# A two-network graph kernel: the last 704 destinations of the second network summed from gathered rows

### Which function is being tuned?

```python
etypes = jnp.argmax(edge_feat, axis=1)
src, dst = (edge_index[0], edge_index[1])
h = node_feat
for _ in range(N_STEPS):
    trans = jnp.einsum('nd,tod->tno', h, W_edge) + b_edge[:, None, :]
    msg = trans[etypes, src]
    a = jax.ops.segment_sum(msg, dst, num_segments=N)
    h = _gru_cell(a, h, W_ih, W_hh, b_ih, b_hh)
```

### Which lines change?

Destinations 2432 to 3135 (704 of them, units 38 to 48) no longer have typed counts: for these units the build makes only the untyped fifth, and nothing is stored to memory. They form 22 windows of 32 destinations; the up to 9 x 128 edges of a window are read from the packed edge list in the build, and in the first network VectorE makes one-hots for them (destination and type of each edge, in fp8), which stay in SBUF. In the second network the two halves of all node states are also stored to memory as rows; in each step GpSimd gathers, for each of the 22 windows, 9 tiles of 128 rows of 512 bytes by the edges' sources, in four buffers, and TensorE multiplies each tile's two halves by its one-hot. Five dense chunks are left (4 of 512, 1 of 384); the work on the windows is put between their tiles, and chunks 5 and 6 get their messages and gates in other places than before. TensorE's loop over the middle chunks is unrolled. A check counts the edges that the windows took.

```diff
@@ -74,6 +74,16 @@
 COUNT = 512.0
 FIFTEEN = 15
 GROUPS = P // H
+U0 = 38
+OFF0 = U0 * UD
+NOFF = NPAD - OFF0
+OW = 32
+NOW = NOFF // OW
+NT = 9
+FILL = 4
+DENSE = 5
+AWAY = 8192
+HOT_WORDS = 6400
...
@@ -334,15 +371,19 @@
                 words = unit[:, u % 2, :].bitcast(F32)
                 typed = T * NB * UD // 4
                 sp.wait_ge(windows_out, (u + 1) * SPU)
-                sp.dma_start(scratch.adj[u, :, :], words[:, 0:typed]).then_inc(unit_out[u % 2], 16)
+                if u == READ_AFTER[-1] + 2:
+                    sp.wait_ge(masks_ready, len(BATCHES))
+                    sp.wait_ge(nodes_cast, NODE_KEYS * len(BATCHES))
+                    sp.wait_ge(off_in, 48)
+                if u < U0:
+                    sp.dma_start(scratch.adj[u, :, :], words[:, 0:typed]).then_inc(unit_out[u % 2], 16)
                 sp.dma_start(keep.adj_words[:, u, :], words[:, typed:]).then_inc(unit_out[u % 2], 16)
                 if u == READ_AFTER[-1] + 2:
-                    sp.wait_ge(masks_ready, len(BATCHES))
                     sp.dma_start(b3_row[:, :], ins["L0_gnn_b3"][L - 1:L, :].broadcast_to((P, D))).then_inc(late_in, 16)
             sp.wait_ge(small_in, 16 * len(small))
             sp.wait_ge(late_in, 16)
-            sp.wait_ge(unit_out[0], 32 * ((NU + 1) // 2))
-            sp.wait_ge(unit_out[1], 32 * (NU // 2))
+            for r in range(2):
+                sp.wait_ge(unit_out[r], stored_before(NU + NU % 2 + r))
...
-                    to = unit[:, u % 2, :].rearrange("p (c w) -> p c w", w=UW)[:, :, j * SLOT:(j + 1) * SLOT].rearrange(
+                    cells = cells_of(u)
+                    to = unit[:, u % 2, :].rearrange("p (c w) -> p c w", w=UW)[:, CELLS - cells:CELLS, j * SLOT:(j + 1) * SLOT].rearrange(
                         "p c (h w) -> p c h w", h=2)
-                    of = win_ps[:, at:at + 2, 0:SLOT // 2 * CELLS].rearrange("p h (w c) -> p c h w", c=CELLS)
+                    of = win_ps[:, at:at + 2, 0:SLOT // 2 * cells].rearrange("p h (w c) -> p c h w", c=cells)
...
-                    nc.vector.tensor_tensor(where[:, r, at, :, :].rearrange("p w k (a b) -> p w k a b", b=2),
+                    kinds = cells_of(u) // NB
+                    k0 = T + 1 - kinds
+                    nc.vector.tensor_tensor(where[:, r, at, k0:, :].rearrange("p w k (a b) -> p w k a b", b=2),
                                             block_hot[:, s, of, :].rearrange("p w (a b) -> p w a b", b=2).unsqueeze(2)
-                                            .broadcast_to((P, n, T + 1, BP // 2, 2)),
-                                            mask_key[:, s, of, :, :].unsqueeze(3).broadcast_to((P, n, T + 1, BP // 2, 2)), ALU.mult
+                                            .broadcast_to((P, n, kinds, BP // 2, 2)),
+                                            mask_key[:, s, of, k0:, :].unsqueeze(3).broadcast_to((P, n, kinds, BP // 2, 2)), ALU.mult
...
-                    cell = i % (SLOT // 2) * CELLS
-                    last = nc.tensor.matmul(win_ps[:, at, cell:cell + CELLS], which[:, r, i, :].bitcast(F8), where8[:, r, i, :, 0:NB], start=True, stop=True)
+                    cells = cells_of(u)
+                    cell = i % (SLOT // 2) * cells
+                    last = nc.tensor.matmul(win_ps[:, at, cell:cell + cells], which[:, r, i, :].bitcast(F8),
+                                            where8[:, r, i, T + 1 - cells // NB:T + 1, 0:NB], start=True, stop=True)
...
@@ -815,7 +903,22 @@
 
 def degree_job(g):
 
-    return g + 1 + sum(u < g * UPG for u in TURN_AFTER + PROJECT_AFTER + [DERIVE_AFTER])
+    return g + 1 + sum(u < g * UPG for u in TURN_AFTER + PROJECT_AFTER + [DERIVE_AFTER, STARTS_AFTER])
+
+
+def starts_job():
+
+    return STARTS_AFTER // UPG + 1 + sum(u <= STARTS_AFTER for u in TURN_AFTER + PROJECT_AFTER + [DERIVE_AFTER]) + 1
+
+
+def cells_of(u):
+
+    return CELLS if u < U0 else NB
+
+
+def stored_before(u):
+
+    return 16 * sum(2 if v < U0 else 1 for v in range(u % 2, min(u, NU), 2))
...
+            def spread_away(i0, i1):
+
+                n = i1 - i0
+                key = away_cell[:, 0:NT * OW].rearrange("p (t i) -> p i t", i=OW)[:, i0:i1, :]
+                nc.vector.tensor_tensor(keep.hot[:, i0:i1, :, :], cells[:, :].unsqueeze(1).unsqueeze(1).broadcast_to((P, n, NT, P)),
+                                        key.unsqueeze(3).broadcast_to((P, n, NT, P)), ALU.is_equal, saturate=False)
...
+            SPREAD = (0, 5, 11, 17, NOW)
             for l in range(L):
                 if l:
                     split(l)
+                else:
+                    read_away()
+                for i in range(SPREAD[l], SPREAD[l + 1]):
+                    spread_away(i, i + 1)
...
+def store_rows(engine, keep, scratch, parity, b0, n):
+
+    dynamic = not isinstance(b0, int)
+    of = keep.halves[:, parity, bass.ds(b0, n) if dynamic else slice(b0, b0 + n), :, :].rearrange("p b i d -> p b (i d)")
+    to = scratch.halves[parity][bass.ds(b0 * P, n * P) if dynamic else slice(b0 * P, (b0 + n) * P), :].rearrange("(b p) f -> p b f", p=P)
+    engine.dma_start(to, of).then_inc(keep.rows_out, 16)
...
@@ -1317,6 +1507,9 @@
             if scratch is not None:
                 for t in range(T):
                     load_tile(sp, keep, scratch, 0, t)
+                for q, b0, n in groups:
+                    sp.wait_ge(lo_ready, q + 1)
+                    store_rows(sp, keep, scratch, 0, b0, n)
...
+SEQUENCE = {0: 0, 1: 1, 2: 2, 3: 3, 5: 4, 4: 5, 6: 6}
+FILLS = -(-NOW // FILL)
+BEHIND, ASIDE = 4, 5
...
-        def steps(eng, chunk):
+        def steps(eng, chunk, unrolled=False):
 
             with eng.Fori(0, STEPS, 2) as s0:
                 for parity in range(2):
                     s = s0 + parity
                     chunk(s, 0, parity)
-                    with eng.Fori(1, FULL, 1) as c:
-                        chunk(s, c, parity)
-                    for c in range(FULL, NCH):
-                        chunk(s, c, parity)
-
...
+                    if unrolled:
+                        for c in range(1, DENSE - 1):
+                            chunk(s, c, parity)
+                    else:
+                        with eng.Fori(1, DENSE - 1, 1) as c:
+                            chunk(s, c, parity)
+                    chunk(s, DENSE - 1, parity)
...
+            def load(s, c, t):
+
+                sp.wait_ge(tile_done, (s * DENSE + c) * T + (t + 1))
+                sp.nop(nofuse=True)
+                load_tile(sp, keep, scratch, c, t)
+
+            def store(s, c, parity):
+
+                n = place(s, c)
+                sp.wait_ge(lo_done, n + 1)
+                sp.nop(nofuse=True)
+                at, w = chunk_at(c)
+                store_rows(sp, keep, scratch, 1 - parity, at // P if isinstance(c, int) else c * (CH // P), -(-w // P))
+
             def chunk(s, c, parity):
-                k = s * NCH + c
-                for t in range(T):
-
-                    sp.wait_ge(tile_done, k * T + (t + 1))
-                    sp.nop(nofuse=True)
-                    load_tile(sp, keep, scratch, c, t)
-
-            def all_but_first(s, c, parity):
-
-                if isinstance(c, int) and c == 0 and parity == 0:
-                    with sp.If(s > 0):
+                if isinstance(c, int) and c == 0:
+                    def first():
+                        for t in range(T - 1):
+                            load(s, 0, t)
+                        store((s,), DENSE - 2, 1 - parity)
+                        store((s,), ASIDE, 1 - parity)
+                        load(s, 0, T - 1)
+                        store((s,), BEHIND, 1 - parity)
+                        store((s,), NCH - 1, 1 - parity)
+                    after_first(sp, s, parity, first)
...
+                else:
+                    for t in range(T - 1):
+                        load(s, c, t)
+                    store(s, c - 2, parity)
...
+        @block.gpsimd
+        def _(pool):
+            with pool.Fori(0, STEPS, 2) as s0:
+                for parity in range(2):
+                    s = s0 + parity
+                    pool.wait_ge(keep.rows_out, s * (16 * NCH) + 16 * NCH)
+                    pool.nop(nofuse=True)
+                    for w in range(NOW):
+                        if w >= FILL:
+                            pool.wait_ge(fetched_done, s * NOW + (w - FILL + 1))
+                            pool.nop(nofuse=True)
+                        for t in range(NT):
+                            row = keep.away_rows[:, t * OW + w:t * OW + w + 1]
+                            nc.gpsimd.indirect_dma_start(fetched[:, w % FILL, t, :], None, scratch.halves[parity],
+                                                         bass.IndirectOffsetOnAxis(ap=row, axis=0)).then_inc(fetched_in[w % FILL], 16)
...
-            def messages(k, c, parity):
-                w = chunk_at(c)[1]
-                pe.wait_ge(near_left, k * T + (T + 2))
-                pe.wait_ge(a_left, k + 1)
```

(283 more changed lines are left out.)

288 lines of the change are left out of this document (182 added, 106 removed).

### Where does the old version spend its time?

How to read it: one execution, slowest core, us unless ns; L and a number is a source line. 1 busy time by engine, 2 the same in 40 slices (tenths; PEclk the granted TensorE clock), 3 DMA queues, 4 the chain that set the end, 5 groups by cost and what they waited for, 6 DMA issues and landing times. The chain is left out here.

```text
span 1815.6 us, 25979 instructions
## 1 busy us (share of the span) xinstructions
PE 1669.5 (92%) x11116; PEld 937.6 (52%) x11116; DVE 449.5 (25%) x917; ACT 466.8 (26%) x612; POOL 74.2 (4%) x84
## 2 busy tenths in 40 slices
PE   3687777999899999999999999999999999999993
PEld 3566554555444445664444566444455644445562
DVE  7889891122501111110111010011011101001114
ACT  2878887445301111100010111111111100001110
POOL 3110080000000000000000000000000000000000
PEclk7877878999699999999999999999999999999996
DMA  4445552000443333343333335333333443432311
GB/s 129 187 178 209 226 228 92 2 2 2 145 145 109 128 106 109 123 168 128 126 110 125 109 104 181 115 119 135 126 100 108 154 145 109 144 109 99 126 46 37
DMA packets 126325, 219.92 MB, mean 121 GB/s; under 512 B 6870, under 2 KB 118471, under 8 KB 126228
## 3 DMA queue, kind: packets, MB, share of 16 engines
q1 hardware_dynamic: 122670, 214.83, 33.6%
q10 hardware_dynamic: 3142, 2.80, 0.6%
q0 software_dynamic: 416, 0.85, 0.2%
HBM read 166.30 MB, written 42.14 MB: 115 GB/s over the span
## 5 line engine op out<-in xcount | busy, mean ns | idle before, releaser
L1500 PE MATMUL near_ps<-ring,halves 128*128 128x512 fp8e4 (+2 forms) x5600 | 1074.8, 353 | 6.7 <-DVE h_new L1590 2.9
L1500 PEld LDWEIGHTS near_ps<-ring,halves 128*128 128x128 f16 x5600 | 548.0, 98 | 531.1 <-issue 33.0
L1544 ACT ACTIVATE near<-near_ps 128x512 f32<-128x512 f32 (+2 forms) x112 | 60.7, 544 | 875.5 <-PE near_ps L1500 660.9
L748 PE MATMUL win_ps<-where,which 128*128 128x125 fp8e4 x1568 | 139.0, 251 | 65.0 <-ACT unit L499 52.2
L499 ACT ACTIVATE unit<-win_ps 128x1000 uint16<-128x1000 f32 x196 | 181.1, 1044 | 25.8 <-PE win_ps L748 14.3
L1601 DVE TENSOR_TENSOR a_sb<-a_ps,a_bias 128x512 f32<-128x512 f32 (+2 forms) x28 | 17.5, 625 | 630.7 <-PE a_ps L1458 630.7
L748 PEld LDWEIGHTS win_ps<-where,which 128*128 128x128 fp8e4 x1568 | 117.5, 114 | 87.1 <-ACT unit L499 51.8
L1607 DVE SCALAR_TENSOR_TENSOR u_sb<-hn_ps,b_hh,r_sb 128x512 f32<-128x512 f32 (+2 forms) x28 | 19.2, 684 | 356.0 <-ACT r_sb L1550 356.0
L911 PE MATMUL h_ps<-adj,parts 128*32 128x384 fp8e4 (+1 forms) x2400 | 106.3, 332 | 0.0
L1458 PE MATMUL a_ps<-near,wet 128*128 128x512 f32 (+2 forms) x224 | 88.9, 540 | 0.5 <-ACT near L1544 0.5
L911 PEld LDWEIGHTS h_ps<-adj,parts 128*32 128x32 bf16 x2400 | 66.9, 94 | 39.8 <-issue 1.6
(11 more groups left out here) (215 smaller groups left out, 855.4 us busy)
## 6 DMA issues: line engine op xcount, KB each, us to landing
ring<-adjacency SPq DMA_DIRECT2D x64, 1600.0 KB, 6.5
adjacency<-unit SPq DMA_DIRECT2D x49, 800.0 KB, 3.4
ring<-adjacency SPq DMA_DIRECT2D x32, 1200.0 KB, 5.4
ring<-adjacency SPq DMA_DIRECT2D x16, 1000.0 KB, 4.9
adj<-unit SPq DMA_DIRECT2D x49, 200.0 KB, 3.5
adj<-in_edge_attr SPq DMA_DIRECT2D x2, 686.0 KB
out<-x_nm SPq DMA_DIRECT2D x1, 1024.0 KB
out<-x_nm SPq DMA_DIRECT2D x1, 512.0 KB
```

What stands on the lines that cost most here:

```text
L748: last = nc.tensor.matmul(win_ps[:, at, cell:cell + CELLS], which[:, r, i, :].bitcast(F8), where8[:, r, i, :, 0:NB], start=True, stop=True)
L1500: last = nc.tensor.matmul(near_ps[:, t % 2, 0:w], keep.halves[:, parity, b, i, :], ring8[:, t, 0:w // UD, b, :], start=(b == 0 and i == 0) ...
L1544: nc.scalar.activation(near[:, t, 0:w], near_ps[:, t % 2, 0:w], ACT.Copy, scale=COUNT / SPLIT).then_inc(near_left, 1)
```

### What were the times without the change?

| | us |
|---|---|
| median of three runs | 1813.15 |
| the profiled execution | 1817.49 |
| its span in the profile | 1815.6 |
| TensorE busy in that span | 1669.5 (92%) |
| VectorE busy | 449.5 (25%) |
| ScalarE busy | 466.8 (26%) |
| GpSimd busy | 74.2 (4%) |
| mean granted TensorE clock | 0.947 |

### Faster or slower?

Run time went down by 2.8%.

The kernel takes 1765.12 us (median of 4 runs, 1758.42 to 1767.44) against 1813.75 us before: a ratio of 0.9724, 95% interval 0.9705 to 0.9744. That is 48.6 us less, where 108 us less were forecast. The profiled execution (1758.42 us, span 1756.8 us) is the fastest of the four.

The account below looks back on a forecast made before the run. The prediction took TensorE to bound the second network. It summed 1813 - 241 (dense columns) + 134 (gathered product) - 8 (shorter build), about 1698, plus 7 for waits at seams: 1705 us, range 1650 to 1785.

Parts of the forecast that it names:

- TensorE sets the time in the second network: Second network: TensorE is the limit, busy 345.00 of 345.00 us from 760 to 1105 us, nearly all on the dense product.
- The dense columns of 704 of 3136 destinations are worth 241 us: Second network's dense product: dropping the last 704 destinations' columns, 22.4% of them, takes away about 241 us.
- The gathered product costs 75 to 95 ns a matmul, 119 to 150 us: Second network: 1584 added matmuls of 128 columns in four steps, 75 to 95 ns each, add 119 to 150 us.
- The shorter build gives 8 us: Build, last 11 units: smaller ScalarE evictions and less work on line 652 save some 8 us.
- Gathers can't start until some 30 us into a step, and must be issued every 1.35 us or faster: GpSimd, second network: 198 gathers per step wait for the step's last stored rows; a step lasts about 300 us.
- The rival with an issue time of 1.7 us: GpSimd gathers: steps of 367 us against some 327, TensorE waiting at every window, kernel near 1970 us; chance of slower 0.18.
- 7 us cover the waits at the seams between steps: Second network, where one step meets the next: waits add 7 us to the sum of about 1698 us.

### Why was the prediction wrong?

The direction was right; the size was not (48.6 us gained where 108 us were forecast), and the measured 1765 us lies inside the forecast range of 1650 to 1785 us. One term failed by far. Point by point:

- *TensorE sets the time in the second network.* Right: it was busy for 345.00 of 345.00 us before (760 to 1105 us), and afterwards, from 500 to 1700 us, every gap of more than 1.1 us ends with a gather.
- *The dense columns of 704 of 3136 destinations are worth 241 us.* The dense product's busy time fell by 231.1 us. Nearly right, 10 us too large.
- *The gathered product costs 75 to 95 ns a matmul, 119 to 150 us.* Measured 107.8 us of busy time, 68 ns each, in the changed kernel, and 101.2 us, 64 ns each, in a kernel with one gather in nine left, where hardly any waits stood between them. The forecast was 26 us too large at its middle. The row that it was taken from, the build's 125-column matmul, ran at a lower clock (0.83 from 220 to 260 us) and stood behind evictions. The Trainium skill's page "TensorE: Matmul & The Clock Gate", section "Back-to-back issue gap", gives some 81 ns for a weight load and a 128-column matmul in a sustained stream; here 72 of them took 4.18 us at a granted clock of 1.00, 58 ns each, and the measurement decides.
- *The shorter build gives 8 us.* The first network started 19.5 us earlier in the profiled execution, and 13 to 16 us earlier in three later kernels that differ from the changed one only in the gathers and have the same build; at the start of the second network 20.4 us were gained in the first and 9.4 to 12.3 us in the others. Too small, by up to 12 us.
- *Gathers can't start until some 30 us into a step, and must be issued every 1.35 us or faster.* They started 35 to 39 us into steps two to four in the trace and came every 1.25 us. The condition was met. (The rival with an issue time of 1.7 us was reckoned from a step of some 327 us before the change; in the trace the four steps before took 1280.9 us, 320 us each, so 47 us more in each of four steps would have ended near 2000 us and not near 1970.)
- *So 7 us cover the waits at the seams between steps.* This is the step that failed: the waits measured 95.3 us. The forecast set the mean pace of the gathers against the length of a step, as though rows could be fetched ahead without bound. They can be fetched four windows (of 32 destinations each) ahead, as there are four gather buffers. The program consumes six windows back to back where one step ends and the next begins, in some 1 to 2 us each, while a window takes 9 x 1.25 = 11.25 us to gather. The fifth and the sixth can't be begun until the first and the second are done, so both are waited for nearly in full, 10.4 to 11.2 us each, at the end of every step: 85.7 of the 95.3 us. The other 9.6 us fall early in a step, where the gathers have only just begun.

That 1765 us still lies inside the range is luck in part. The waits came out 88 us above the allowance and the dense product gave 10 us less than forecast, but the cheaper gathered product (26 us) and the shorter start (up to 12 us) hid part of the miss.

The main cause of the shortfall is therefore this ring of four buffers against a burst of six windows. With five buffers in place of four, and nothing else changed, the waits were 43.2 us and the kernel took 1715.0 us; with six, 11.8 us and 1688.5 us, inside the forecast range and 16.5 us under the forecast. A slow gather is not the main cause: with one gather in nine left and four buffers the kernel took 1668.4 us, so pace and traffic of the gathers were worth at most 20 us beyond what six buffers brought. GpSimd stood still for a free buffer for 113.4 us in the changed kernel: the engine that TensorE waited for had time to spare, in the wrong place. The forecast's strongest way to the other side, an issue time of 1.7 us, did not come about.

A small part is clock. Around two such waits (1055 to 1085 us in the trace) the granted clock was 0.63 on average: right behind the first one, after TensorE had stood idle for 11.15 us, it was 0.50, the lower of the two levels (1.2 GHz), and the 18 matmuls of a window took 2.08 us there, where 18 took 1.17 us with six buffers and no wait ahead of them. The dense product and the gathered one were 843.7 and 107.8 us against 839.3 and 101.2 us in the kernel with one gather in nine left, almost without waits: some 11 us in all four steps, an estimate of what the clock cost at most, since the gathers' traffic differs too.

### What carries over to other kernels?

A producer that is fast enough on average still stalls its consumer if the consumer takes more than the ring holds at one go: count the longest run of items consumed back to back, and each one beyond the number of buffers can cost nearly a full production time (here 10.4 to 11.2 us of waiting for 11.25 us of gathering). Look at both sides of the ring in the trace: if the producer waits for free buffers and the consumer for data within one period, suspect the ring or the order of consumption before the pace, and test it with one buffer more. Spreading those six windows between dense tiles may do the same as two more buffers; that was not tried.

### What did the runs show of the hardware that was not expected?

- The gathers are very regular: 0.94 us busy in the median (0.94 to 1.44) and 0.30 us gap, so 1.25 us for 128 rows of 512 bytes, long runs of them in a row, and so even where they and the dense loads keep the DMA engines 88% busy (1120 to 1140 us). GpSimd's line in the timeline is not the transfer: the last of the nine gathers of a window ended at 1068.30 us, and TensorE, which waited for them, went on at 1070.77, 2.47 us later. At the eight waits at the ends of steps this took 1.7 to 3.7 us. The Trainium skill's page "Perfetto Trace Analysis", section "DMA Instruction — SWDGE (GPSIMD)", says that the profiler's end of such an instruction is when the descriptors are written and not when the data has moved; the trace agrees.
- In the build, one 0.68 us multiply on VectorE took 7.42 us:

```profile
254.63 7.40 POOL L468 TENSOR_TENSOR x_nm<-x_nm,late 128x3200 f32<-128x3200 f32 x1
```
```profile
254.56 0.68 DVE L697 TENSOR_TENSOR hot_words<-iota_twice,node_key 128x1024 uint16<-128x1024 bf16 x1
255.17 7.42 DVE L723 TENSOR_TENSOR which<-hot_words 128x1024 uint16<-128x1024 uint16 x1
262.50 0.26 DVE L728 TENSOR_TENSOR where<-hot_words,mask_key 128x224 uint16<-128x224 uint16 x1
```

It began 0.54 us after a 7.40 us operation on GpSimd began and ended 0.56 us after that one ended. The kernel before shows the like (the same multiply took 7.26 us there, beside 6.94 us on GpSimd). In the three kernels that differ from the changed one only in the gathers (five buffers, six, one gather in nine) the operation on GpSimd, 7.92 us there, met another VectorE instruction, one of 1.08 us in the median, which took 7.80 to 7.81 us, while no instance of the multiply was held. So the long time goes with the GpSimd operation and not with the VectorE line. The Trainium skill's page "SBUF — State Buffer", section "SBUF: two separate sides", describes a port pair that VectorE and GpSimd lock for a whole instruction; the traces fit that, but no run here took the GpSimd operation away to test it.
